# Softmax denominators from ScalarE's row sums over the maximum tiles, instead of a product with ones

### What is the reference?

```python
# x: 8 x 1024 x 512, 16 heads of width 32, 8 experts
attn  = einsum('bhqd,bhkd->bhqk', Q, K) * scale;  attn = where(causal, attn, -inf)
y     = einsum('bhqk,bhkd->bhqd', softmax(attn), V)
x     = layernorm(x + y @ W_O.T)
probs = softmax(x @ router_w.T + router_b);  top1 = argmax(probs)
x     = layernorm(x + (x @ expert_w[top1].T + expert_b[top1]) * max(probs))
```

### What was edited?

The exponential is now also taken on the maximum tiles. For each head of each such tile ScalarE computes exp(tile extreme minus score) with a running row sum (`accum_out`), after VectorE has reduced the tile. A unit has 48 of these instructions. The sums of the two column halves are combined with exp(tile extreme minus row extreme), inverted as one 128 x 32 tile, transposed by TensorE through `y_ps`, copied, written to DRAM and read back spread over the 32 partitions of each head. VectorE then needs one multiplication for each half of a unit, from `y_ps` to `rows`. The product with ones, its copy, and the reciprocals of 128 x 128 go. The bank of `den_ps` becomes a third bank for the maxima. The weights of Q carry the factor minus scale, so maxima become minima, and the shift enters the scores as two rows (high and low part) in place of one, which makes the score product 98 rows deep.

```diff
+                def sum_tile(u, i):
+                    qb, heads, j, cols, _ = MAX_TILES[i]
+                    act.wait_ge(min_seen.sem, min_seen.at(b, MTILES * u + i + 1))
+                    for place, h in enumerate(heads):
+                        part = max_bank(u, i)[:, place * cols:(place + 1) * cols]
+                        e = nc.scalar.activation(part, part, ACT.Exp, bias=tile_min[:, j, h, qb:qb + 1], scale=-1.0,
+                                                 accum_out=tile_sum[:, u % 2, j, h, qb:qb + 1])
+                    e.then_inc(max_free.sem, 1)
...
-                def copy_sums(n):
...
-                    nc.scalar.activation(sums[:, :], den_ps[:, :], ACT.Copy).then_inc(sums_copied.sem, 1)
...
+                            if j and h == 0:
+                                for i in laid(maxima(u, j - 1), 4):
+                                    sum_tile(u + 1, i)
+                            for i in laid(maxima(u, j), h):
+                                sum_tile(u + 1, i)
...
-            return (maxp + score)[i % 4] if u == 0 else maxp[i % 2]
+            return (maxp + score)[i % 5] if u == 0 else maxp[i % 3]
...
-                        nc.vector.reciprocal(sums[:, cols], sums[:, cols]).then_inc(recip_done.sem, 1)
-                        dve.wait_ge(recip_done.sem, recip_done.at(b, count))
-                        nc.vector.tensor_tensor(y_of(n)[:, t, :], y_of(n)[:, t, :], sums[:, cols], ALU.mult)\
-                            .then_inc(y_ready.sem, 1)
+                    dve.wait_ge(inv_in.sem, inv_in.at(b, 16 * (n + 1)))
+                    nc.vector.tensor_tensor(y_of(n), y_ps[:, :].rearrange("p (t q) -> p t q", q=P),
+                                            inv_all[:, :].rearrange("p (t q) -> p t q", q=P),
+                                            ALU.mult).then_inc(y_ready.sem, 1)
...
+                def invert(u):
+                    dve.wait_ge(share_ready.sem, share_ready.at(b, u + 1))
+                    dve.wait_ge(max_free.sem, max_free.at(b, MTILES * (u + 1)))
+                    nc.vector.tensor_tensor(share[:, :, :, :], share[:, :, :, :], tile_sum[:, u % 2, :, :, :], ALU.mult)\
+                        .then_inc(inv_step.sem, 1)
...
+                    nc.vector.reciprocal(row_inv[:, :], row_inv[:, :]).then_inc(inv_ready.sem, 1)
...
+            def spread(b, u, t):
+                if t == 0:
+                    sp.wait_ge(inv_copied.sem, inv_copied.at(b, u + 1))
+                    sp.dma_start(inverse, inv_t).then_inc(inv_out.sem, 16)
...
+                sp.dma_start(inv_all[:, :], of.unsqueeze(1).to_broadcast([4, DH, BANK])).then_inc(inv_in.sem, 16)
...
-                        mm = nc.tensor.matmul((den_ps if sums_too else y_ps)[DH * h:DH * (h + 1), c:BANK],
-                                              ones_f[:, :] if sums_too else v[:, kb, head * DH:(head + 1) * DH],
+                        mm = nc.tensor.matmul(y_ps[DH * h:DH * (h + 1), c:BANK], v[:, kb, head * DH:(head + 1) * DH],
...
+                def transpose_inverse(u):
+                    pe.wait_ge(inv_ready.sem, inv_ready.at(b, u + 1))
+                    pe.wait_ge(y_ready.sem, y_ready.at(b, HALVES * u))
+                    nc.tensor.transpose(y_ps[0:4 * ROWT, 0:P], row_inv[:, :], ident[:, :]).then_inc(inv_full.sem, 1)
```

More of the change, by code:

```diff
@@ L41 @@
 EPS = 1e-5
-MASKED = -1e30
+MASKED = 1e30
 HI, LO = 0, 1
@@ L144, in _, with attend @@
                                         ALU.subtract).then_inc(x_low, 1)
-def attend(nc, region_end, xt, xt_raw, x_t, x_rows, router_w_t, router_b, w_qk_parts, w_vo, dispatched):
+def attend(nc, region_end, xt, xt_raw, x_t, x_rows, router_w_t, router_b, w_qk_parts, w_vo, inverse, dispatched):
     with ExitStack() as ctx:
@@ L170, in attend @@
         x_in = xt_raw[:, :, 0:D]
[L171 to L174, removed]
+        inv_all = sb("inv_all", [P, BANK])
+        tile_min = sb("tile_min", [P, 2, 4, ROWT])
+        row_min = sb("row_min", [P, 4 * ROWT])
+        tile_sum = sb("tile_sum", [P, 2, 2, 4, ROWT])
+        above = sb("above", [P, 2, 4, ROWT])
+        share = sb("share", [P, 2, 4, ROWT])
+        row_inv = sb("row_inv", [P, 4 * ROWT])
+        turned = sb("turned_rows", [3 * 4 * ROWT, P], F32R)
+        shift = [turned[4 * ROWT * i:4 * ROWT * (i + 1), :] for i in range(2)]
+        inv_t = turned[2 * 4 * ROWT:, :].bitcast(F32)
         ident = sb("ident", [P, P])
@@ L244, in attend @@
         max_full = signal("max_full", UNITS * MTILES)
-        max_free = [signal(f"max_free{i}", UNITS * MTILES // 2) for i in range(2)]
+        min_seen = signal("min_seen", UNITS * MTILES)
+        max_free = signal("max_free", UNITS * MTILES)
         max_step = signal("max_step", UNITS)
         max_ready = signal("max_ready", UNITS)
+        above_ready = signal("above_ready", UNITS)
+        share_ready = signal("share_ready", UNITS)
+        inv_step = signal("inv_step", 2 * UNITS)
+        inv_ready = signal("inv_ready", UNITS)
+        inv_full = signal("inv_full", UNITS)
+        inv_copied = signal("inv_copied", UNITS)
+        inv_out = signal("inv_out", UNITS * 16, dma=True)
+        inv_in = signal("inv_in", UNITS * HALVES * 16, dma=True)
+        shift_high = signal("shift_high", UNITS)
         neg_in = signal("neg_in", UNITS * 16, dma=True)
@@ L349, in opening_maxima, with opening_sums @@
             return range(MTILES * (j - 1) // (len(OPENING) - 1), MTILES * j // (len(OPENING) - 1)) if j else range(0)
+        def opening_sums(j):
+            done = [0] + [max(opening_maxima(i).stop - 2, 0) for i in range(len(OPENING))] + [MTILES]
+            return range(done[j], done[j + 1])
         def tiles_made(j):
@@ L394, in load_wv @@
                 sp.dma_start(q_st[WV_SET][:, :, :].rearrange("p h n -> p (h n)").bitcast(F32), w_vo[0]).then_inc(done, 16)
+            def spread(b, u, t):
+                if t == 0:
+                    sp.wait_ge(inv_copied.sem, inv_copied.at(b, u + 1))
+                    hold(sp, held_sp)
+                    sp.dma_start(inverse, inv_t).then_inc(inv_out.sem, 16)
+                    sp.wait_ge(inv_out.sem, inv_out.at(b, 16 * (u + 1)))
+                    hold(sp, held_sp)
+                sp.wait_ge(y_ready.sem, y_ready.at(b, HALVES * u + t))
+                hold(sp, held_sp)
+                of = inverse.rearrange("(h t) c -> h (t c)", h=4)[:, t * BANK:(t + 1) * BANK]
+                sp.dma_start(inv_all[:, :], of.unsqueeze(1).to_broadcast([4, DH, BANK])).then_inc(inv_in.sem, 16)
             def send(b, u):
@@ L427, in one_pass @@
                 hold(sp, held_sp)
+                spread(b, 0, 0)
                 send(b, 2)
+                hold(sp, held_sp)
+                spread(b, 0, 1)
                 hold(sp, held_sp)
@@ L431, in one_pass @@
                 hold(sp, held_sp)
+                spread(b, 1, 0)
                 send(b, 3)
                 hold(sp, held_sp)
+                spread(b, 1, 1)
+                hold(sp, held_sp)
                 weighed(sp, b, GROUPS * 2)
+                hold(sp, held_sp)
                 sp.dma_start(q_st[WO_SET][:, :, :].rearrange("p h n -> p (h n)").bitcast(F32), w_vo[1]).then_inc(wo_in.sem, 16)
+                spread(b, 2, 0)
+                if last:
+                    spread(b, 2, 1)
                 if not last:
@@ L443, in one_pass @@
                         load_xt(b + 1, k)
+                    hold(sp, held_sp)
+                    spread(b, 2, 1)
+                    hold(sp, held_sp)
                     weighed(sp, b, GROUPS * 3)
+                    hold(sp, held_sp)
                     load_wv(wv_in.sem)
+                spread(b, 3, 0)
+                spread(b, 3, 1)
+                if not last:
                     hold(sp, held_sp)
@@ L599, in high_y, with shares @@
+                def shares(u):
+                    act.wait_ge(above_ready.sem, above_ready.at(b, u + 1))
+                    act.wait_ge(inv_step.sem, inv_step.at(b, 2 * u))
+                    nc.scalar.activation(share[:, :, :, :], above[:, :, :, :], ACT.Exp, scale=-1.0)\
+                        .then_inc(share_ready.sem, 1)
                 def high_y(tb):
[L601 to L604, removed]
+                    if tb in (0, QUARTER):
+                        act.wait_ge(y_ready.sem, y_ready.at(b, UNITS * HALVES - 1 + tb // QUARTER))
@@ L610, in high_y @@
                     nc.scalar.activation(parts[:, tb % 2, HI, :], rows[:, tb, 0:D], ACT.Copy).then_inc(y_high.sem, 1)
-                for name in OPENING:
+                for j, name in enumerate(OPENING):
+                    for i in opening_sums(j):
+                        sum_tile(0, i)
                     if name[0] == "p":
@@ L616, in one_pass @@
                         take_v(b, name[1])
-                negate(0)
+                for i in opening_sums(len(OPENING)):
+                    sum_tile(0, i)
+                shift_by_high(0)
+                shift_rows(0)
                 take_v(b, ROWT - 1)
```

(95 more changed lines are left out.)

90 lines of the change are left out of this document (39 added, 51 removed).

### What does the profiler show before the change?

How to read it: one execution, slowest core, us unless ns; L and a number is a source line. 1 busy time by engine, 2 the same in 40 slices (tenths; PEclk the granted TensorE clock), 3 DMA queues, 4 the chain that set the end, 5 groups by cost and what they waited for, 6 DMA issues and landing times. The chain is left out here.

```text
span 2868.7 us, 51268 instructions
## 1 busy us (share of the span) xinstructions
PE 2637.7 (92%) x16384; PEld 1617.3 (56%) x16385; DVE 1562.2 (54%) x2843; ACT 1066.6 (37%) x2153; POOL 660.3 (23%) x1022
## 2 busy tenths in 40 slices
PE   3999999999999999999999999999999999917997
PEld 2654665447554765466545755475546654515886
DVE  2566446644565356644664556435663566436665
ACT  2245323541345224532354134522453244313333
POOL 2111131203111221112121311122112310133665
PEclk9999999999999999999999999999999999958999
DMA  8422152314331242315231433124221421035443
GB/s 289 116 77 90 36 163 65 99 49 123 111 93 49 66 148 71 100 31 155 71 93 53 132 98 97 49 82 138 72 92 48 134 71 60 23 121 173 147 147 113
DMA packets 131006, 282.95 MB, mean 99 GB/s; under 512 B 33026, under 2 KB 42242, under 8 KB 128452
## 3 DMA queue, kind: packets, MB, share of 16 engines
q1 hardware_dynamic: 100920, 208.62, 24.0%
q0 software_dynamic: 28304, 70.64, 8.2%
q10 hardware_dynamic: 1536, 0.53, 0.1%
HBM read 133.04 MB, written 47.53 MB: 63 GB/s over the span
## 5 line engine op out<-in xcount | busy, mean ns | idle before, releaser
L638 ACT ACTIVATE probs<-score 128x512 f32<-128x512 f32 (+3 forms) x1536 | 691.0, 489 | 817.4 <-PE score L944 517.9
L695 DVE TENSOR_REDUCE tile_max<-maxp 128x1 f32<-128x512 f32 (+3 forms) x1072 | 679.3, 659 | 495.7 <-PE maxp L929 344.3
L940 PE MATMUL score<-q_stack,k_stack 97*128 97x512 f32 (+2 forms) x1536 | 550.3, 411 | 17.6 <-ACT probs L638 16.3
L880 PE MATMUL proj<-xt,w_qk 128*128 128x512 f32 x1536 | 462.5, 416 | 63.5 <-DMA w_qk<-w_qk_parts 49.7
L924 PE MATMUL maxp<-k_stack,q_stack 96*128 96x512 f32 (+2 forms) x1360 | 459.5, 392 | 6.2 <-DVE tile_max L695 5.5
L924 PEld LDWEIGHTS maxp<-k_stack,q_stack 96*128 96x128 f32 x1360 | 236.8, 190 | 298.7 <-issue 217.3
L940 PEld LDWEIGHTS score<-q_stack,k_stack 97*128 97x128 f32 x1536 | 291.0, 195 | 198.4 <-ACT probs L638 175.4
L880 PEld LDWEIGHTS proj<-xt,w_qk 128*128 128x128 f32 x1536 | 283.7, 195 | 121.3 <-DMA w_qk<-w_qk_parts 49.4
L962 PE MATMUL y_ps<-probs,v 128*32 128x512 f32 (+3 forms) x3072 | 329.1, 500 | 8.9 <-DVE rows L719 7.9
L962 PE MATMUL den_ps<-probs,ones_f 128*32 128x512 f32 (+3 forms) x3072 | 327.7, 498 | 0.0
L377 POOL DMA_DIRECT2D q_stack<-parts x256 | 126.9, 503 | 535.3 <-DVE parts L682 533.2
(11 more groups left out here) (138 smaller groups left out, 2297.6 us busy)
## 6 DMA issues: line engine op xcount, KB each, us to landing
w_qk<-w_qk_parts SPq DMA_DIRECT2D x64, 512.0 KB, 3.7
q_stack<-w_vo_parts SPq DMA_DIRECT2D x16, 2048.0 KB, 7.8
q_stack<-parts SPq DMA_DIRECT2D x512, 64.0 KB, 2.4
k_stack<-parts SPq DMA_DIRECT2D x512, 64.0 KB, 2.4
got<-dispatched SPq DMA_DIRECT2D x75, 257.0 KB, 2.7
xt_raw<-x_t SPq DMA_DIRECT2D x32, 512.0 KB, 4.4
q_stack<-parts POOLq DMA_DIRECT2D x256, 64.0 KB, 2.4
k_stack<-parts POOLq DMA_DIRECT2D x256, 64.0 KB, 2.3
```

What stands on the lines that cost most here:

```text
L638: nc.scalar.activation(probs[:, 4 * (n % 2) + h, c:BANK], score[h % 2][:, c:BANK], ACT.Exp, scale=SCALE).then_inc(exp_done.sem, 1)
L695: nc.vector.tensor_reduce(tile_max[:, j, heads[0]:heads[-1] + 1, qb], tiles, AX.X, ALU.max)\
L880: mm = nc.tensor.matmul(proj[bank][:, :], w_qk[:, o, ws, k, :], xt[:, xs, k, t * BANK:(t + 1) * BANK], start=c == 0, stop=c == 3 * KT - 1)
L940: mm = nc.tensor.matmul(score[h % 2][:, c0:BANK], k_st[u % SETS][0:3 * DH + 1, h, kb * P:(kb + 1) * P], q_st[u % SETS][0:3 * DH + 1, h, t ...
```

### What were the times without the change?

| quantity | before |
|---|---|
| time, median of 3 runs | 2856.08 us |
| profiled execution, its own time | 2870.72 us |
| span of that execution | 2868.7 us |
| TensorE (PE) busy | 2637.7 us, 92% |
| VectorE (DVE) busy | 1562.2 us, 54% |
| ScalarE (ACT) busy | 1066.6 us, 37% |
| GpSimd (POOL) busy | 660.3 us, 23% |
| product with ones into `den_ps`, all passes | 327.7 us of TensorE |
| reciprocals of the sums, all passes | 242.2 us of VectorE, 256 of 946 ns |
| mean granted TensorE clock | 0.97 of full speed |

### What happened to the run time?

The kernel now needs 4.3% more time.

| | before | after |
|---|---|---|
| median | 2857.81 us (10 runs, 2855.25 to 2872.32) | 2982.69 us (10 runs, 2970.22 to 3020.89) |
| ratio to the kernel before | | 1.0427, 95% interval 1.0398 to 1.0456 |
| profiled execution: time, span | 2870.72 us, 2868.7 us | 2972.15 us, 2970.4 us |
| TensorE busy | 2637.7 us | 2610.7 us |
| VectorE busy | 1562.2 us | 1325.1 us |

The ratio leaves out the slowest run, 3020.89 us. The kernel became 4.3% slower, some 125 us. The product that took 327.7 us is gone, and TensorE is busy for only 27 us less.

The account below looks back on a forecast made before the run. TensorE was taken to bound the kernel. The units save 14 us a pass; the opening's 2 and the inverse wait's 2 to 3 leave about 9 or 10, 76 us over eight passes: 2780 us, between 2690 and 2875.

Parts of the forecast that it names:

- The load on ScalarE: First three units: the 48 new exponentials, 23.5 us a unit, put ScalarE at about 48 to 52 us in each.
- The danger named with it: Row sum costing each instruction 0.2 us or more: ScalarE 58 us, third unit loses 9, kernel about 2880 us; slower 0.20.
- two engines with about 50 us of work each were to finish a unit in 54 us: Units: TensorE and ScalarE about equal, working in order through few banks; 54, 54, 54 and 37 us, 14 less a pass.
- TensorE's time was reckoned at full clock: Units: without the product with ones, about 10.2 us a unit, TensorE needs about 49, 49, 39 and 35 us.
- the 2 us that were expected of the opening: Opening: 23.5 us more of ScalarE fit beside VectorE, but late release of banks should cost 2 us.
- The opening before was said to run at VectorE's pace: Opening before the change: VectorE sets the pace, busy 24.3 of 31.8 us, with ScalarE busy 3.1.
- The wait for the transposed inverse: Start of units: waiting for the transposed inverse should cost another 2 to 3 us a pass.
- The read of the spread inverses: Spread through DRAM: it has half a unit to land and should not be waited for.

### Why was the prediction wrong?

The prediction was 2780 us, 2690 to 2875, with a chance of 0.75 for faster. The kernel took 2982.69 us, against 2857.81 before.

**The main cause.** The 48 extra exponentials of a unit, with their row sums, were put on ScalarE, which takes them in turn with the exponentials of the scores, and TensorE gets a bank of the maxima back only when they are done. With them left out (VectorE frees the banks) and all else in place, the kernel took 2774.83 us (ratio 0.969, interval 0.9626 to 0.9755) instead of 2982.69 (1.0427): they cost 211 us. What they paid for returned much less than it had cost before. Taking TensorE's old load away, with the exponentials left out, brought the kernel from 2884.28 us (1.0103) to 2774.83 (0.969), 118 us by the ratios, where the product with ones had been 327.7 us busy. The rest of the change cost 29 us: +29 - 118 + 211 is +122 us.

**The load on ScalarE was right in size.** It was put at 48 to 52 us in each of the first three units. Measured were 49.7, 49.8 and 51.6 us in the fourth pass. The danger named with it, a row sum of 0.2 us or more that would bring ScalarE to 58 us, did not come: without the row sums the exponential of a maximum tile takes 0.57 us from start to start, with them 0.66, so that a row sum costs 0.09 us. Exponentials without row sums brought the kernel to 2907.44 us (1.0173), so the row sums are 73 of the 211 us and the exponentials themselves the other 138. The third unit lost 11 us all the same, 2 more than the 9 of that danger, with a ScalarE of 51 us and not 58.

**The step that failed first: two engines with about 50 us of work each were to finish a unit in 54 us.** The prediction put 54, 54, 54 and 37 us for the four units. Measured were 60.0, 61.2, 60.8 and 43.7 us on average, 27 us a pass over, and in eight passes this is the whole miss, 2983 against 2780 us. The extra exponentials can only run while the maxima are made, in 8 or 9 of a unit's 12 groups. The third unit of the fourth pass, cut where the maxima end, shows it. The columns are start and end, length, busy us (and instructions) of TensorE's matmuls, its weight loads, VectorE, ScalarE and GpSimd, then the granted clock, the DMA share and GB/s; first the kernel before:

```profile
1161.10:1204.60 43.50, 42.56 (x290) 19.91 (x290) 31.48 (x53) 23.71 (x46) 9.53 (x4) 1.00 0.22 73
1204.60:1210.80 6.20, 5.86 (x66) 3.04 (x65) 2.77 (x7) 2.64 (x10) 0.00 (x0) 1.00 0.02 7
```

then the changed kernel:

```profile
1201.20:1257.60 56.40, 49.81 (x218) 24.36 (x217) 27.10 (x47) 48.47 (x140) 9.43 (x4) 0.76 0.20 69
1257.60:1265.80 8.20, 7.82 (x41) 3.85 (x40) 0.59 (x2) 3.16 (x11) 0.00 (x0) 0.50 0.02 5
```

In the stretch with the maxima ScalarE has 48.5 us to do, and before the change all engines were through with it in 43.5 us. That alone makes the unit longer, whatever TensorE saves. But 48.5 us and a rest of 6.2 us as before would be 54.7, about the forecast, and the two parts took 56.4 and 8.2 us. ScalarE's work does not fill the stretch: it stands idle for 8 us of it, and TensorE, partly at half clock, for 6.6 us, of which 6.0 are waits for the bank that the new exponentials hold. A lower clock is not all of it either. With the product of probs and v made twice in the third unit alone, the second unit of the fifth pass, itself as in the changed kernel, ran at full clock:

```profile
1487.94:1544.53 56.59, 50.76 (x306) 30.17 (x306) 29.70 (x52) 49.43 (x150) 7.83 (x16) 1.00 0.31 83
```

ScalarE 49.4 us, TensorE 50.8, and the unit 56.6 and not 54. The shortest stretches of the four units of the changed kernel in the first seven passes, 57.4, 57.8, 58.4 and 40.6 us, are 214 us against the 199 forecast: 15 of the 27 us are missing already there.

**The step that failed as well: TensorE's time was reckoned at full clock.** The prediction took 10.2 us off each unit and kept the clock of before, giving 49, 49, 39 and 35 us of TensorE. With the product gone the granted clock fell: from 1.00, 1.00, 1.00 and 0.98 in the four units to 0.94, 0.90, 0.79 and 0.87. That this comes with TensorE's lighter load was shown twice. With the product of probs and v made twice in the changed kernel, so that TensorE had its old load, the clock was 0.98, 0.99, 0.93 and 1.00; without the extra exponentials it was 0.97, 0.92, 0.87 and 0.88, and 0.99, 0.97, 0.96 and 1.00 with the product made twice. What the clock costs is read from the fourth unit, whose work is the same in every pass: in the changed kernel 40.6 us at 0.96, about 45.4 at 0.81 and 51.8 at 0.64. The means of the four units add up to 226 us, their shortest stretches to 214: by that estimate the clock is 11 to 12 us a pass, about 90 us of the end. The clock can't be set by itself, so this share was worked out and not isolated; in the third unit, which never came above 0.86, even the shortest stretch ran at 0.79. Even at full clock the product was worth less than its busy time: in the fourth unit 47.2 us with the product twice and 39.9 with it once, 7.3 us and not 10.2.

Here the fall itself, the changed kernel in the third and fourth units of the fourth pass, in stretches of 4 us:

```profile
1236.00:1240.00 4.00, 3.76 (x19) 1.59 (x19) 1.88 (x4) 4.00 (x12) 0.00 (x0) 1.00 0.00 0
1240.00:1244.00 4.00, 3.80 (x15) 1.27 (x14) 1.94 (x3) 4.00 (x11) 2.37 (x1) 1.00 0.00 0
1244.00:1248.00 4.00, 3.34 (x12) 1.63 (x15) 2.07 (x3) 3.71 (x12) 0.00 (x0) 0.59 0.00 0
1248.00:1252.00 4.00, 4.00 (x17) 1.47 (x9) 1.09 (x2) 2.31 (x7) 0.00 (x0) 0.50 0.00 0
...
1296.00:1300.00 4.00, 3.74 (x14) 1.14 (x13) 0.00 (x0) 3.09 (x6) 1.84 (x2) 0.50 0.00 0
1300.00:1304.00 4.00, 4.00 (x16) 2.50 (x13) 0.00 (x0) 1.19 (x2) 0.48 (x1) 0.66 0.00 0
1304.00:1308.00 4.00, 4.00 (x25) 2.36 (x24) 1.57 (x3) 2.08 (x5) 1.28 (x1) 1.00 0.16 32
```

ScalarE is busy for all of 1236 to 1244 us, TensorE gets banks only at its pace and runs few matmuls (19 and 15 in 4 us, where the third unit before ran 27 on average, 290 in 43.5 us); then its clock goes from 1.00 to 0.50, 2.4 to 1.2 GHz, and stays there for over 50 us, through the rest of the third unit and most of the fourth, until the first 12 matmuls of the output product follow one another without a gap, from 1301.9 us on. The Trainium skill, TensorE: Matmul & The Clock Gate, section "What's actually happening", says "the default state is throttled, and activity releases the throttle"; the rows agree with it in the rise, and in the fall as far as TensorE was thinly fed: it was not idle but busy for 3.3 to 3.8 us of each of the three stretches of 4 us.

**The smaller terms.** Opening and closing together went from 94.0 to 95.8 us, about the 2 us that were expected of the opening. ScalarE's added work only just fitted there: it is now busy for 29.67 of 30 us. The opening before was said to run at VectorE's pace (24.3 of 31.8 us busy), but TensorE was fuller, with 28.07 us. The wait for the transposed inverse was priced at 2 to 3 us a pass; all of the change but the exponentials and the product came to 29 us in eight passes, 3.6 a pass. The read of the spread inverses was not expected to be waited for; VectorE stood 124.9 us for it. Issued earlier, the wait fell to 65.3 us and the kernel took 2968.49 us (1.0354, interval 1.0296 to 1.0412, which overlaps that of the changed kernel): by the ratios a sixth of the loss, if that.

**What stays open.** How the 211 us divide between ScalarE's own pace, the longer time that each bank of the maxima is held, and the clock was not isolated. Without row sums the third unit stayed at 61 us while its clock fell to 0.75, so these are tied. No run gave TensorE more banks for the maxima, or the extra exponentials another place in ScalarE's order.

### What carries over to other kernels?

Work moved from the busiest engine to one with slack has to be fitted into the stretch in which it can run, not into the average of a stage: compare both engines there, and where they come out near each other, leave room for the hand-over of banks between them: here two engines busy for 49 and 51 us made a unit of 56.6 us at full clock. Time taken off TensorE need not be worth its busy time (here 118 of 327.7 us); where what is left of its work is thin, look at the granted clock by stretch and reckon the remaining matmuls at the lower level too. A square of four runs (new load in or out, old load in or out) prices the two sides of such a trade.

### What did the runs show of the hardware?

- TensorE at half clock for over 50 us (1248 to 1300 us) although its busy time is 3.6 to 4.0 us in every 4: few and stretched instructions count as busy in the rows, so the clock has to be read in its own column.
- The same 213 matrix instructions of the last unit took 39.9 us at clock 1.00 and 45.7 us at 0.81: in that unit the clock acts on much of the time, but less than in proportion (39.9 / 0.81 would be 49.3).
- Each row sum is an instruction of its own, 272 ns long on average, but it lengthens a 512-column exponential by only 0.09 us from start to start (0.57 to 0.66 us). The exponential of the scores, which reads no bias from a tile and writes to `probs`, takes 0.47 to 0.48 us.
- Adding about 10 us of work to TensorE in each unit of the changed kernel cost only 1.5 to 3.5 us a unit, the clock rising from 0.79 to 0.93 in the third.
